# Attention of one graph layer: two heads' scores on the two row halves of TensorE, and one software pipeline over all heads

**Profiler page.** The page is one execution under the profiler, slowest core; times in us unless marked ns, Lnnn a source line. Parts: engine busy times, 40 slices in busy tenths (PEclk is TensorE's granted clock), DMA queues, the critical chain, the costliest instruction groups (busy, mean ns, idle before and its releaser), DMA issues. The chain is left out here.

```text
span 2063.4 us, 27883 instructions
## 1 busy us (share of the span) xinstructions
PE 1801.1 (87%) x9341; PEld 1096.5 (53%) x9342; DVE 931.1 (45%) x1852; ACT 626.9 (30%) x1186; POOL 83.2 (4%) x104
## 2 busy tenths in 40 slices
PE   0997999789999999997579999999993669999788
PEld 0665454346556566564434444444441458888645
DVE  3999446324344343453511111111112359889751
ACT  0223311124344343441111111101100137878641
POOL 0000001000000000003200000000002000000020
PEclk9999999999999999999689999999996669999978
DMA  5000310100000000005163513742004133332010
GB/s 188 2 2 16 114 58 1 36 11 1 1 10 0 10 0 0 1 1 200 27 224 137 222 62 132 287 174 107 20 5 91 36 131 137 130 130 110 30 48 3
DMA packets 80324, 149.37 MB, mean 72 GB/s; under 512 B 28481, under 2 KB 36825, under 8 KB 76153
## 3 DMA queue, kind: packets, MB, share of 16 engines
q1 hardware_dynamic: 70729, 134.04, 18.1%
q10 hardware_dynamic: 5040, 9.18, 1.3%
q0 software_dynamic: 4480, 5.14, 1.1%
HBM read 127.45 MB, written 20.87 MB: 72 GB/s over the span
## 5 line engine op out<-in xcount | busy, mean ns | idle before, releaser
L1297 PE MATMUL up<-w,y 128*128 x544 | 240.1, 600 | 6.3 <-issue 4.7
L1320 PE MATMUL down<-w,o 128*128 x544 | 238.1, 596 | 3.2 <-ACT o L1358 3.2
L815 PE MATMUL scores<-k_t,q_t 128*125 128x512 f32 (+1 forms) x480 | 220.6, 548 | 4.3 <-ACT probs L873 4.3
L1358 ACT ACTIVATE o<-hid_turned,b_now 128x128 f32<-128x128 f32 x272 | 72.2, 416 | 414.5 <-PE hid_turned L1307 414.5
L1297 PEld LDWEIGHTS up<-w,y 128*128 128x128 f32 x544 | 102.8, 191 | 133.8 <-issue 133.8
L757 PEld LDWEIGHTS turned<-ident,probs 125*125 125x125 f32 x800 | 118.0, 187 | 100.6 <-issue 61.5
L1320 PEld LDWEIGHTS down<-w,o 128*128 128x128 f32 x544 | 102.6, 191 | 126.5 <-issue 126.5
L303 PE MATMUL sums<-hot_src,hot_dst 128*125 128x512 bf16 (+1 forms) x600 | 114.3, 347 | 52.8 <-DVE hot_src L286 52.7
L861 ACT ACTIVATE probs_t<-turned 125x500 f32<-125x500 f32 (+1 forms) x160 | 77.4, 484 | 251.9 <-PE turned L757 251.8
L1396 DVE COPY y<-up 128x512 f32<-128x512 f32 x68 | 47.0, 692 | 224.2 <-PE up L1297 224.2
L757 PE MATMUL turned<-ident,probs 125*125 125x125 f32 x800 | 131.7, 279 | 9.4 <-DVE probs_t L931 5.7
(11 more groups left out here) (294 smaller groups left out, 2292.2 us busy)
## 6 DMA issues: line engine op xcount, KB each, us to landing
w<-in_L_ffn_W SPq DMA_DIRECT2D x16, 4096.0 KB, 15.0
logs<-log_rows SPq DMA_DIRECT2D x40, 610.4 KB
log_rows<-log_part SPq DMA_DIRECT2D x10, 610.4 KB
src_halves<-halves_rows SPq DMA_DIRECT2D x8, 610.4 KB
src_halves<-fifths_rows SPq DMA_DIRECT2D x8, 610.4 KB
slots_in<-zeros SPq DMA_DIRECT2D x1, 4608.0 KB, 26.6
y<-slots_in ACTq DMA_DIRECT2D x18, 256.0 KB, 3.5
slots_out<-y ACTq DMA_DIRECT2D x17, 256.0 KB, 2.1
```

The costliest lines, as they stand in the source:

```text
L815: ins = pe.matmul(scores[0:P, h, c0:c0 + w], q_t[:, h, P * t:P * t + P], k_t[:, c0:c0 + w], start=True, stop=True)
L1297: ins = pe.matmul(up[:, f % 2], rows_t[:, c], w[:, c, 512 * f:512 * f + 512], start=(c == 0), stop=(c == C - 1))
L1320: ins = pe.matmul(down[:], hid_t[:, f], w[:, f], start=(f == 0), stop=(f == FB - 1))
```

**Old kernel.**

| | value |
|---|---|
| time of the kernel, median | 2060.85 us |
| the profiled execution: own time / span | 2065.16 us / 2063.4 us |
| TensorE (PE) busy in the span | 1801.1 us (87%) |
| VectorE (DVE) busy in the span | 931.1 us (45%) |
| ScalarE (ACT) busy in the span | 626.9 us (30%) |
| first and last turning of a block of probabilities | 446.0 us / 933.7 us |
| PE waits for DVE or ACT in 430 to 950 us, all together | 15.4 us |
| projections of queries and keys, PE busy | 72.9 us |

**Computes.**

```python
q = (x @ Wq + bq).reshape(b, s, H, HD)          # b = 1, s = 1250, H = 8, HD = 64
k = (x @ Wk + bk).reshape(b, s, H, HD)
v = (x @ Wv + bv).reshape(b, s, H, HD)
scores = jnp.einsum('bqhd,bkhd->bhqk', q, k) / jnp.sqrt(jnp.float32(HD))
attn = jax.nn.softmax(scores, axis=-1)
o = jnp.einsum('bhqk,bkhd->bqhd', attn, v).reshape(b, s, d) @ Wo + bo
```

**Change tried.** The zeroed copies of the queries go: each head's scores are now a product over its own 64 rows, at row position 0 or 64 of the array, and the pieces of both heads alternate. The unit of work is a tile with both heads. Its 20 blocks are turned in five groups of four through two banks. The scores of both heads lie in five banks without a gap to a bank's end (head 1 starts at column 1310); VectorE no longer only reduces them, it copies them to SBUF scaled by -1/8 and takes the minimum in the same instruction, and exp runs in place in SBUF. The four pairs form one pipeline of 43 steps written out without a loop; the projection of the next pair stands in the step in which that pair starts, and the values are computed in the first two steps.

```diff
-            scores = b.ps(stage, "scores", [128, 2, 3 * 512])
-            turned = b.ps(stage, "turned", [128, 512])
-            mixed = b.ps(stage, "mixed", [128, 512])
+        scores = b.ps(ctx, "scores", [128, 5 * 512])
+        turned = b.ps(ctx, "turned", [128, 2, 512])
+        mixed = b.ps(ctx, "mixed", [128, 512])
+        back = mixed[0:P, 128:256]
...
+        PIECES = ((0, 0, 512, 0), (1, 0, 226, 1310), (1, 226, 512, 1536), (0, 512, 512, 512), (1, 738, 512, 2048), (0, 1024, 226, 1024))
...
-                            for part, (c0, w) in enumerate(COLS):
-                                if j < U:
-                                    ins = pe.matmul(scores[0:P, h, c0:c0 + w], q_t[:, h, P * t:P * t + P], k_t[:, c0:c0 + w],
-                                                    start=True, stop=True)
-                                elif part == 0 and not last:
-                                    project(x)
-                                turn(i, j, part)
-                                mix(i, j, max(0, 2 * part - 1), 2 * part + 1)
...
+                def score(n):
+                    i, t = divmod(n, T)
+                    for x, (h, c0, w, to) in enumerate(PIECES):
...
+                        elif x == 0:
+                            pe.wait_ge(shift_ok, 2 * n)
...
+                        rows = slice(HD * h, HD * h + HD)
+                        ins = pe.matmul(scores[0:P, to:to + w], q_t[rows, P * t:P * t + P], k_t[rows, c0:c0 + w],
+                                        start=True, stop=True, tile_position=(HD * h, 0))
...
+                for n in range(N + 3):
+                    if 2 <= n < N + 2:
+                        turn(n - 2, 0)
+                        turn(n - 2, 1)
+                    if n >= 3:
+                        mix(n - 3, 0, 5)
+                    if 2 <= n < N + 2:
+                        turn(n - 2, 2)
+                        turn(n - 2, 3)
+                    if n >= 3:
+                        mix(n - 3, 5, T)
+                    if 2 <= n < N + 2:
+                        turn(n - 2, 4)
+                    if n < N and n % T == 0:
+                        i = n // T
+                        pe.wait_ge(w_qk_in, 32 * i + 32)
+                        if i > 0:
+                            pe.wait_ge(shift_ok, 2 * n)
+                        for x in range(6):
+                            project(i, x)
+                    if n >= 3:
+                        pe.wait_ge(mixed_out, n - 2)
+                        pe.transpose(back, mixed_t[:, (n - 3) % 2], keep.ident[:]).then_inc(back_ok, 1)
+                    if n < N:
+                        score(n)
+                    if n < 2:
+                        for t in range(5 * n, 5 * n + 5):
+                            value(t)
...
+                def exp(n, h):
+                    k = (2 * n + h) % KEPT
+                    act.wait_ge(shift_ok, 2 * n + h + 1)
+                    act.activation(probs[:, n % 2, h], probs[:, n % 2, h], ACT.Exp, bias=shift[:, n % 2, h:h + 1], scale=-1.0,
+                                   accum_out=total[:, k:k + 1]).then_inc(probs_ok, 1)
...
+                def least(n, h):
+                    v.wait_ge(scores_ok, 2 * n + 2)
+                    v.tensor_scalar(probs[:, n % 2, h], row_of(h), -S, 3e38, ALU.mult, ALU.min,
+                                    accum_out=shift[:, n % 2, h:h + 1]).then_inc(shift_ok, 1)
```

More of the change, by code:

```diff
@@ L608, in attention @@
     PAIRS = H // 2
-    U = 2 * T
+    N = PAIRS * T
+    S = HD ** -0.5
+    KEPT = 8
+    GROUPED = 5
+    JOBS = C * len(QUADS)
     with ExitStack() as ctx:
@@ L616, in attention @@
         w_qk = b.sb(ctx, "w_qk", [128, 2, C, 128])
+        q_t = b.sb(ctx, "q_t", [128, NODES])
+        k_t = b.sb(ctx, "k_t", [128, NODES])
+        probs = b.sb(ctx, "probs", [P, 2, 2, NODES])
+        probs_t = b.sb(ctx, "probs_t", [P, 2, T, 2, P])
+        mixed_t = b.sb(ctx, "mixed_t", [128, 2, P])
+        shift = b.sb(ctx, "neg_max", [P, 2, 2])
+        total = b.sb(ctx, "total", [P, KEPT])
+        share = b.sb(ctx, "share", [P, 2, 2])
+        scores = b.ps(ctx, "scores", [128, 5 * 512])
+        turned = b.ps(ctx, "turned", [128, 2, 512])
+        mixed = b.ps(ctx, "mixed", [128, 512])
+        back = mixed[0:P, 128:256]
         v_in = b.sem(ctx, "v_in")
@@ L619, in attention @@
         w_qk_in = b.sem(ctx, "w_qk_in")
[L620 to L631, removed]
-                    for k in range(2):
[L633 to L661, removed]
@@ new lines, in attention @@
+        y_turned = b.sem(ctx, "y_turned")
+        y_t_ok = [b.sem(ctx, f"y_t_ok_{name}") for name in ("scalar", "vector")]
+        proj_ok = b.sem(ctx, "proj_ok")
+        q_ok = b.sem(ctx, "q_ok")
+        k_ok = b.sem(ctx, "k_ok")
+        value_ok = b.sem(ctx, "value_ok")
+        vals_ok = b.sem(ctx, "vals_ok")
+        rest_ok = b.sem(ctx, "rest_ok")
+        scores_ok = b.sem(ctx, "scores_ok")
+        shift_ok = b.sem(ctx, "shift_ok")
+        probs_ok = b.sem(ctx, "probs_ok")
+        turned_ok = [b.sem(ctx, f"turned_ok{g}") for g in range(GROUPED)]
@@ new lines, in attention, with row_of @@
+        copied = [b.sem(ctx, f"copied{g}") for g in range(GROUPED)]
+        mixed_ok = b.sem(ctx, "mixed_ok")
+        mixed_out = b.sem(ctx, "mixed_out")
+        back_ok = b.sem(ctx, "back_ok")
+        share_ok = b.sem(ctx, "share_ok")
+        back_out = b.sem(ctx, "back_out")
+        PIECES = ((0, 0, 512, 0), (1, 0, 226, 1310), (1, 226, 512, 1536), (0, 512, 512, 512), (1, 738, 512, 2048), (0, 1024, 226, 1024))
+        def row_of(h):
+            return scores[0:P, 1310 * h:1310 * h + NODES]
@@ new lines, in bank_of, with members, kept_at @@
+        def bank_of(x):
+            return (0, 512, 1536, 2048, 0, 512)[x]
+        def members(g):
+            if g == GROUPED - 1:
+                return [(s, h) for s in range(8, T) for h in range(2)]
+            return [(s, g % 2) for s in range(4 * (g // 2), 4 * (g // 2) + 4)]
+        def kept_at(m, g):
+            if g == GROUPED - 1:
+                return probs_t[:, m % 2, 8:T].rearrange("p s h d -> p (s h) d")
+            s0 = 4 * (g // 2)
+            return probs_t[:, m % 2, s0:s0 + 4, g % 2]
@@ new lines, in turned_at, with jobs, _, project @@
+        def turned_at(m, g):
+            return turned[0:P, (GROUPED * m + g) % 2, 0:4 * P]
+        def jobs():
+            for q, (t0, n) in enumerate(QUADS):
+                for c in range(C):
+                    yield c, t0, n
+        with nc.Block() as block:
+            @block.sync
+            def _(sp):
+                sources = [a["L0_ffn_" + n].rearrange("(c p) n -> p c n", p=128) for n in ("Wq", "Wk")]
+                for k in range(2):
+                    sp.dma_start(w_qk[:, k], sources[k][:, :, 0:128]).then_inc(w_qk_in, 16)
+                for k, n in enumerate(("bq", "bk")):
+                    sp.dma_start(bq[:, k], a["L0_ffn_" + n].rearrange("(i p) -> p i", p=128),
+                                 allow_slow_non_contiguous=True).then_inc(bqk_in, 16)
+                sp.dma_start(w_v[:], a["L0_ffn_Wv"].rearrange("(c p) n -> p c n", p=128)).then_inc(v_in, 16)
+                sp.dma_start(bv[:], a["L0_ffn_bv"].unsqueeze(0).to_broadcast([P, D])).then_inc(v_in, 16)
+                for i in range(1, PAIRS):
+                    sp.wait_ge(proj_ok, 6 * i)
+                    for k in range(2):
+                        sp.dma_start(w_qk[:, k], sources[k][:, :, 128 * i:128 * i + 128]).then_inc(w_qk_in, 16)
+            @block.tensor
+            def _(pe):
+                def project(i, x):
+                    if x == 4:
+                        pe.wait_ge(k_ok, 3 * i + 1)
+                    if x == 5:
+                        pe.wait_ge(q_ok, 3 * i + 1)
+                    c0, w = COLS[x // 2]
+                    to = bank_of(x)
+                    for c in range(C):
+                        ins = pe.matmul(scores[:, to:to + w], w_qk[:, 1 - x % 2, c], y_t[:, c, c0:c0 + w],
+                                        start=(c == 0), stop=(c == C - 1))
+                    ins.then_inc(proj_ok, 1)
+                def value(t):
+                    if t == 0:
+                        pe.wait_ge(v_in, 32)
+                    if t >= 2:
+                        pe.wait_ge(vals_ok, t - 1)
+                    for c in range(C):
+                        ins = pe.matmul(turned[0:P, t % 2, 0:D], y_t[:, c, P * t:P * t + P], w_v[:, c],
+                                        start=(c == 0), stop=(c == C - 1))
+                    ins.then_inc(value_ok, 1)
+                def score(n):
+                    i, t = divmod(n, T)
+                    for x, (h, c0, w, to) in enumerate(PIECES):
+                        if t == 0:
+                            if x == 0:
+                                pe.wait_ge(k_ok, 3 * i + 3)
+                                pe.wait_ge(q_ok, 3 * i + 2)
+                            if x == 3:
```

(175 more changed lines are left out.)

210 lines of the change are left out of this document (removed).

**Effect.** Run time went down by 7.0%.

The changed kernel takes 1917.56 us (median of 4 runs, 1916.15 to 1918.51) against 2061.11 us for the kernel before (median of 4 runs): 143.5 us less, a ratio of 0.9302 with a 95% interval of 0.9286 to 0.9318. The forecast was 1940 us.

What follows compares the result with a forecast made beforehand. TensorE was taken to bound the attention inside a pair; 40 tiles save 124 us and seams add 4 us: 2061 - 124 + 4 = 1941 us. It predicted 1940 us, 8 times in 10 between 1912 and 1978 us.

Steps and rivals of the forecast that it cites:

- TensorE's own stream: Inside a pair of the attention, TensorE bounds: busy all 30 us, VectorE 14.10, ScalarE 12.42; new tile 7.8 us, 3.1 less.
- the seams: Between pairs, the first scores wait for the last keys: about 1 us each, 4 us added in all.
- The forecast's rival: Row halves do not overlap: only changes are saved, about 1.5 us a tile, time about 2003 us; no chance given.
- score term: Scores of a tile fall from 4.2 to about 2.5 us if row halves overlap; pieces don't pair up perfectly.
- Fewer changes between kinds of work: Per tile on TensorE, some 18 changes cost 2.5 us, about 0.14 us each; about seven stay, 1.0 us.
- A loss of granted clock: Denser array at 0.7 clock: pairs take 557 us where 498 stand, about 2120 us; chance of slower 0.03.

**Why the prediction was right, and where its sum was off.**

**What bounds the attention.** The forecast took TensorE's own stream as the bound, before and after. That held inside a pair: with the copies of turned blocks in the kernel before cut to a quarter of their columns, a tile stayed at 10.91 us, and in the changed kernel TensorE is busy 30.00 of 30 us, with VectorE at 19.26 and ScalarE at 16.60 us. Between the pairs it did not hold before, see the seams below.

**The main cause.** The two heads' scores run at the same time on the two row halves of the array. With both heads put on the same half, in the same sizes, banks and order, the kernel took 2005.39 us (one run, on a chip where the kernel before took 2065.61 us) in place of 1917.56 us, and the scores of a tile 4.39 us in place of 2.30 us: 2.09 us a tile, 84 us over 40 tiles, more than half of the 143.5 us. The Trainium skill, page "TensorEngine Tiling (Array Packing)", section "Key Properties", says that different tiles of the array can load weights and multiply in parallel; these runs agree with that rule, 2.30 us against 4.39 us. The forecast's rival, no overlap and about 2003 us, is what the run on one half shows: its price was right, and the case did not come.

**The size of the score term.** The forecast gave the scores 2.5 us, since pieces of 512 and 226 columns taken strictly in order can't pair up, and put the change to the next kind of work on top. They took 2.30 us with that change, which leaves about 2.1 us of streaming, half of 4.2 us in full. This step missed, by 0.4 us a tile: TensorE does not hold one half back for the other as strictly as that. Even with head 0's pieces all ahead of head 1's, the scores took 3.26 us, not the 4.4 us of a single half.

**Fewer changes between kinds of work.** The forecast gave each change 0.14 us and saved 1.5 us a tile. The tile with both heads on one half took 9.72 us against 10.91 us before, and scores, turning, values and the turn back stream the same in both: 1.19 us a tile, 48 us in all, is what 12 fewer pieces of work of one kind gave (7 a tile where there were 19), 0.10 us each. The price depends on the kinds: four more changes between turning and values, alone, cost 0.17 us each (tile 8.32 us, kernel 1943.34 us). The Trainium skill, same page and section, says that changing the tiling mode drains TensorE; the value products sit on column halves and the turning on the whole array, and the 0.17 us agree with it, though no run separates this drain from what else a change costs. So fewer changes saved 0.3 us a tile less than forecast and the overlap 0.4 us more (2.09 us against 1.7), and the tile came out at 7.63 us against 7.8 us: 131 us, not 124.

**The seams.** This is the step that failed. The forecast added 4 us, as if the first scores of a pair waited for the last keys and as if the old seams cost nothing. In the changed kernel a pair takes 93.1 us, exactly ten tiles and the projection: no wait. The old pair took 128.5 us, 2.6 us more than its ten tiles and projection; with the copies of turned blocks cut short in the kernel before, a pair took 126.2 us and the kernel 9 us less, so 2.3 of the 2.6 us were waits for the copies out of the single bank. The old start was 5.7 us longer, by a wait of 2.3 us for a bias and one of 3.4 us for a memset at the border of two blocks of code. In place of +4 us the term was -15 us, most of the distance between 1940 and 1917.56 us.

**The clock.** A loss of granted clock was named as the way to slower. It did not happen: the granted clock is 1.00 in every stretch of 30 us from 440 to 770 us. Its price of 2120 us took 498 us for today's pairs, where the forecast's own 436 us of tiles and 72.9 us of projections are 509 us and would give 2109 us; nothing hung on it.

The terms in sum: 84 us of overlap, 48 us of fewer changes and 15 us of seams, start and end make up the 146.2 us between the borders of the attention in the two traces. This divides the gain and does not check it: the 84 and 48 us are the two parts of one difference, and 1.5 of the 15 us are what is left over. Of the 15 us the run with the short copies bears out the seams; the 5.7 us of the start were read from the two traces and not tested by a run of their own.

**What to carry to other kernels.**

Where a contraction is 64 long and two independent ones are at hand, put them on the two row halves: here that halved the streaming of the scores, while zeros that fill up the rows cost the full price. (The two heads' pieces also went into different banks in turn; sharing one at the same time was not tried.) Then count the changes between kinds of work on the engine that bounds: they show as no wait at all, only as the distance between starts above the streaming time, here 0.10 to 0.17 us each. Make pieces long, and give the buffer between them as many banks as two adjacent pieces need: while other work stood between two groups, the copies of the single bank cost nothing; where nothing stood between them, at the ends of the old pairs, they cost 2.3 us each time, and with two groups always side by side one bank in place of two cost 87 us. A wait that is small in the sum can still be a whole seam, so look at the distance between the starts of two pairs as well as of two tiles.

**What the runs showed of the hardware.**

Program order does not keep the row halves apart. With all six instructions of head 0 ahead of all six of head 1, the scores took 3.26 us; in the run on a single half twelve instructions took 4.39 us, so 1.13 us were saved by overlap, although the last piece of head 0, 226 of its 1250 columns, streams for only about 0.38 us (an estimate: 226/1250 of 2.09 us). The Trainium skill, page "TensorE: Matmul & The Clock Gate", section "The mechanism", says that matmuls start and end in program order. By that rule the overlap here could have been no more than head 0's last instruction, about 0.19 us (an estimate, half of its last piece). The trace differs from it, and the measurement decides. One half takes a new instruction of 512 columns every 0.43 us and shows two at a time; here there are four in the array before head 0's last piece starts at 539.55 us (windows view of the score lines):

```profile
539.15:539.25 0.10, 0.10 (x4) 0.10 (x2) 1.00 0.00 0
```

By the single starts, one row of six runs from 537.73 us on with its last piece at 539.55 us, and a second row of six from 538.70 us on with its last piece at 540.52 us, both at the rate of one half. So head 1's stream began 0.97 us after head 0's, ahead of head 0's last three instructions, which stand before it in the program and start at 539.12, 539.55 and 539.74 us.

Inside the pairs the clock fell in one place. In the run with one bank for turned blocks the windows view shows 0.66 granted in 440 to 455 us, and one tile's scores take twice their time there (windows, then timeline):

```profile
440.00:455.00 15.00, 11.91 (x60) 8.27 (x60) 4.24 (x7) 6.28 (x11) 0.00 (x0) 0.66 0.00 0
```

```profile
446.46 4.53 PE L746 MATMUL scores<-k_t,q_t 64*125 64x512 f32 x12
```

4.53 us against 2.37 us is the lower of the two levels, 1.2 and 2.4 GHz. Just before, at 438.59 us, that kernel had begun its first tile of turnings, five groups in a row with nothing between them but waits of 0.68 to 0.77 us for the bank, after one of 0.88 us for the values. The third group, at 441.38 us, is the first slow one (1.20 us against 0.67 us). Later tiles have such a wait only twice, with values and scores between, and from 455 us on the clock was full again. That the waits brought the clock down is not shown by a run of its own; the changed kernel turns its first tile with two waits for the banks, of 0.24 and 0.29 us, and keeps the full clock.
